# The weights of three of eight experts loaded within the last attention batch, gate and up interleaved by expert

### Which function is being tuned?

```python
h = _L0_tok_ref(x, ...)                          # keep 262 of 375 rows of each of 32 batches, by score
h = h + _L0_attn_ref(_layernorm(h), ...)         # 12 heads, mixed before and after the softmax
h = h + _L0_ffn_ref(_layernorm(h), ...)          # the part that the change acts on:

logits = (xf @ router_w.T)                       # 8384 rows, 8 experts
top_logits, top_idx = jax.lax.top_k(logits, 2)
top_w = jax.nn.softmax(top_logits, axis=-1)
for e in range(E):                               # E = 8, hidden width 768, C = 192
    w_e = jnp.sum(top_w * (top_idx == e), axis=-1)
    h = jax.nn.silu(xf @ Wg[e].T) * (xf @ Wu[e].T)
    out = out + h @ Wd[e].T * w_e[:, None]
```

### Which lines change?

Gate and up of one expert are joined in HBM (`WguT`) and in SBUF, where `wgu` is now `[128, 3 * E, 2, F]`: an expert is one block of 3 tiles, each with gate beside up, and comes with one DMA instead of two. The allocations of the first stage are reordered, so that the first three experts' blocks lie over tensors that are last used early in the last batch. SyncE loads these three within the body of batch 31, ahead of its store of batch 30; the other five are loaded in `heads_over`. ScalarE rounds the three at step PROJ (9) of the last body instead of two at step N2T (18), and VectorE splits three instead of two at step PROJ + 3. TensorE's operand in `gate_up` is addressed by tile instead of by column.

```diff
+FIRST = 3
 ...
+        wq = alloc(att, "wq", ...)          # these eleven now come first
+        early, hnT, hn, x_in, qs, q_full, tokp, gw, parts, xr = ...
         pT = alloc(att, "pT", [TILE, 3, H, KEEP])
         qh = alloc(att, "qh", [128, 4, RT * ROWS], F32R)
         kT = alloc(att, "kT", [128, 2 * 4 * KEEP], F32R)
 ...
-        wgu = alloc(ffn, "wgu", [128, 2, 3 * E * F], F32R)
+        wgu = alloc(ffn, "wgu", [128, 3 * E, 2, F], F32R)
 ...
+            def load_weights(experts):
+                for e in experts:
+                    src = WguT[:, e * 4 * F:(e + 1) * 4 * F].rearrange("p (j w f) -> p j w f", j=2, w=2)
+                    sp.dma_start(raw[:, 3 * e + 1:3 * e + 3, :, :], src).then_inc(raw_loaded[e], 16)
+            def first_experts():
+                sp.wait_ge(dots_ready, B)
+                sp.wait_ge(place_ready, B)
+                sp.wait_ge(hnT_psum, B)
+                sp.wait_ge(v_psum, B)
+                sp.wait_ge(v_ready, B)
+                sp.wait_ge(q_full_ready, 2 * NG * B)
+                sp.wait_ge(qh_hi, 2 * NG * B)
+                sp.wait_ge(qh_lo, 2 * NG * B)
+                load_weights(range(0, FIRST))
 ...
+                if b == B - 1:
+                    first_experts()
                 if prev:
                     store(b - 1)
 ...
-            def load_weights(experts):
-                for e in experts:
-                    for k in range(2):
-                        src = (WgT, WuT)[k][:, e * 2 * F:(e + 1) * 2 * F].rearrange("p (j f) -> p j f", j=2)
-                        sp.dma_start(raw3[k][:, 1:3, e, :], src).then_inc(raw_loaded[k][e], 16)
 ...
-                load_weights(range(0, E // 2))
+                load_weights(range(FIRST, E))
             batches_ahead(sp, body, heads_over)
-            load_weights(range(E // 2, E))
             sp.dma_start(wd[:], WdT).then_inc(wd_loaded, 16)
 ...
-            batches(act, body, {N2T: lambda: round_weights((0, 1)), ROUTE + 3: lambda: round_weights((2,))})
+            batches(act, body, {PROJ: lambda: round_weights(range(0, FIRST)), ROUTE + 3: lambda: round_weights((FIRST,))})
 ...
-            round_weights(range(3, E))
+            round_weights(range(FIRST + 1, E))
 ...
-                    ins = pe.matmul(bank[k][:, 0:2 * PF].rearrange("p (w f) -> p w f", w=2), xT,
-                                    wgu[:, :, bass.ds(at * F + tile * E * F + k * PF, PF)],
+                    ins = pe.matmul(bank[k][:, 0:2 * PF].rearrange("p (x w f) -> p x w f", x=1, w=2), xT,
+                                    wgu[:, bass.ds(at * 3 + tile, 1), :, k * PF:(k + 1) * PF],
 ...
-            batches(dve, body, {PROJ + 3: lambda: split((0, 1))})
+            batches(dve, body, {PROJ + 3: lambda: split(range(0, FIRST))})
 ...
-            split((2, 3))
+            split(range(FIRST, FIRST + 2))
 ...
-            split(range(4, E))
+            split(range(FIRST + 2, E))
```

More of the change, by code:

```diff
@@ L101, with build @@
 PF = F // PARTS
+FIRST = 3
 BLANKS = SLOTS // 128 ** 2
 PAIRS = TILES // 2 + 1
-def build(nc, x, tok, early_w, late_w, WgT, WuT, WdT, out, xs, who, n_rows):
+def build(nc, x, tok, early_w, late_w, WguT, WdT, out, xs, who, n_rows):
     outer = ExitStack()
@@ L151, in build @@
         att = ExitStack()
+        wq = alloc(att, "wq", [128, 4, 2 * DUP + C], F32R)
+        early = alloc(att, "early", [128, sum(EARLY.values())])
+        hnT = alloc(att, "hnT", [128, 3, KEEP], F32R)
+        hn = alloc(att, "hn", [TILE, 3, DUP])
+        x_in = alloc(att, "x_in", [TILE, 3, XW])
+        qs = alloc(att, "qs", [128, 2, QP])
+        q_full = alloc(att, "q_full", [128, Q_RING, 2, GW])
+        tokp = alloc(att, "tokp", [NP, sum(TOK.values())])
+        gw = alloc(att, "gw", [NP, C])
+        parts = alloc(att, "parts", [NP, TPP, C])
+        xr = alloc(att, "xr", [NP, X_RING, TPP, XW])
         pT = alloc(att, "pT", [TILE, 3, H, KEEP])
@@ L155, in build @@
         kT = alloc(att, "kT", [128, 2 * 4 * KEEP], F32R)
-        q_full = alloc(att, "q_full", [128, Q_RING, 2, GW])
-        wq = alloc(att, "wq", [128, 4, 2 * DUP + C], F32R)
-        early = alloc(att, "early", [128, sum(EARLY.values())])
         w_raw = early[:, columns(EARLY, "w_raw")].rearrange("p (j c) -> p j c", j=2)
@@ L163, in build @@
         wz = alloc(att, "wz", [128, Z_RING, ROWS])
[L164 to L167, removed]
         nobody = alloc(att, "nobody", [128, 128, 2], U32)
         blank = alloc(att, "blank", [128, DUP])
-        xr = alloc(att, "xr", [NP, X_RING, TPP, XW])
-        tokp = alloc(att, "tokp", [NP, sum(TOK.values())])
-        gw = alloc(att, "gw", [NP, C])
         c0 = alloc(att, "c0", [NP, 1])
@@ L178, in build @@
         junk = alloc(att, "junk", [NP, 2, N])
-        parts = alloc(att, "parts", [NP, TPP, C])
         dots = alloc(att, "dots", [NP, X_RING, TPP])
@@ L242, in build @@
         ffn = ExitStack()
-        wgu = alloc(ffn, "wgu", [128, 2, 3 * E * F], F32R)
-        wg, wu = wgu[:, 0, :], wgu[:, 1, :]
+        wgu = alloc(ffn, "wgu", [128, 3 * E, 2, F], F32R)
         wd = alloc(ffn, "wd", [128, E * (F // 128) * C])
@@ L259, in build @@
         yo = alloc(ffn, "yo", [128, 2, C])
-        w3 = [w.rearrange("p (j e f) -> p j e f", j=3, e=E) for w in (wg, wu)]
-        raw3 = [w.bitcast(F32) for w in w3]
+        raw = wgu.bitcast(F32)
         ffn.close()
@@ L301, in build @@
         wd_loaded = sem("wd_loaded")
-        raw_loaded = [[sem(f"{name}_loaded{e}") for e in range(E)] for name in ("gate", "up")]
+        raw_loaded = [sem(f"raw_loaded{e}") for e in range(E)]
         first_hi, rest_hi = sem("first_hi"), sem("rest_hi")
@@ L903, in round_weights @@
                     for k in range(2):
-                        act.wait_ge(raw_loaded[k][e], 16)
-                        nc.scalar.activation(w3[k][:, 0, e, :], raw3[k][:, 1, e, :], ACT.Copy).then_inc(first_hi, 1)
+                        act.wait_ge(raw_loaded[e], 16)
+                        nc.scalar.activation(wgu[:, 3 * e, k, :], raw[:, 3 * e + 1, k, :], ACT.Copy).then_inc(first_hi, 1)
                         wait(act, rest_split, 2 * e + k - 1)
-                        nc.scalar.activation(hh[:, k, :].bitcast(F32R), raw3[k][:, 2, e, :], ACT.Copy, scale=sign[:, 0:1]).then_inc(rest_hi, 1)
-            batches(act, body, {N2T: lambda: round_weights((0, 1)), ROUTE + 3: lambda: round_weights((2,))})
+                        nc.scalar.activation(hh[:, k, :].bitcast(F32R), raw[:, 3 * e + 2, k, :], ACT.Copy, scale=sign[:, 0:1]).then_inc(rest_hi, 1)
+            batches(act, body, {PROJ: lambda: round_weights(range(0, FIRST)), ROUTE + 3: lambda: round_weights((FIRST,))})
             act.wait_ge(ed_ready, B)
             act.sem_inc(att_over, 1)
-            round_weights(range(3, E))
+            round_weights(range(FIRST + 1, E))
             act.wait_ge(att_over, 4)
@@ L1510, in split @@
                         dve.wait_ge(first_hi, 2 * e + k + 1)
-                        dve.tensor_tensor(w3[k][:, 1, e, :], raw3[k][:, 1, e, :], raw3[k][:, 0, e, :], ALU.subtract).then_inc(first_split, 1)
+                        dve.tensor_tensor(wgu[:, 3 * e + 1, k, :], raw[:, 3 * e + 1, k, :], raw[:, 3 * e, k, :], ALU.subtract).then_inc(first_split, 1)
                         dve.wait_ge(rest_hi, 2 * e + k + 1)
-                        dve.scalar_tensor_tensor(out=w3[k][:, 2, e, :], in0=raw3[k][:, 2, e, :], scalar=kept[:, 0:1], in1=hh[:, k, :],
+                        dve.scalar_tensor_tensor(out=wgu[:, 3 * e + 2, k, :], in0=raw[:, 3 * e + 2, k, :], scalar=kept[:, 0:1], in1=hh[:, k, :],
                                                  op0=ALU.mult, op1=ALU.add).then_inc(rest_split, 1)
-            batches(dve, body, {PROJ + 3: lambda: split((0, 1))})
+            batches(dve, body, {PROJ + 3: lambda: split(range(0, FIRST))})
             dve.wait_ge(slots_ready, B)
@@ L1593, in up @@
         last = rows[CA:C]
-        return np.stack([rows[0:CA], np.concatenate([last, last])], axis=2).reshape(128, -1)
+        return np.stack([rows[0:CA], np.concatenate([last, last])], axis=2)
     down = np.ascontiguousarray(np.transpose(np.asarray(L0_ffn_Wd).reshape(E, C, F // 128, 128), (3, 0, 2, 1))).reshape(128, -1)
@@ L1622 @@
         "late_w": np.concatenate([late[n].reshape(128, -1) for n in LATE], axis=1),
-        "WgT": up(L0_ffn_Wg), "WuT": up(L0_ffn_Wu), "WdT": down,
+        "WguT": np.stack([up(L0_ffn_Wg), up(L0_ffn_Wu)], axis=3).reshape(128, -1), "WdT": down,
     }
```

### What did one profiled run look like?

One profiled execution on the slowest core, in us unless ns is written; L12 is line 12 of the kernel. 1 busy time (PEld: TensorE's weight loads), 2 busy tenths in 40 slices (PEclk: granted clock), 3 DMA queues, 4 the chain that ended last, 5 costly groups with the idle time before them and its releaser, 6 DMA issues. The chain is left out here.

```text
span 2581.6 us, 70479 instructions
## 1 busy us (share of the span) xinstructions
PE 2448.7 (95%) x21633; PEld 2259.9 (88%) x21634; DVE 1577.6 (61%) x5307; ACT 1673.2 (65%) x4906; POOL 1630.7 (63%) x1871
## 2 busy tenths in 40 slices
PE   1999999999999999999999999379999999999998
PEld 1899999999999999999999999268888888888887
DVE  6687887878788788778788775623333333333332
ACT  2888888888888888888888887533333333333332
POOL 4667777777777787777777764334444444444443
PEclk9999999999999999999999999689999999999999
DMA  2111111111111111111211101732222222222222
GB/s 61 45 28 37 33 28 36 33 28 36 34 27 35 35 25 36 36 25 35 37 25 29 30 13 23 209 95 36 37 36 38 36 36 37 36 37 36 36 37 30
DMA packets 124205, 101.75 MB, mean 39 GB/s; under 512 B 48310, under 2 KB 113014, under 8 KB 123827
## 3 DMA queue, kind: packets, MB, share of 16 engines
q0 software_dynamic: 41856, 41.42, 9.7%
q1 hardware_dynamic: 82098, 57.12, 9.6%
HBM read 59.15 MB, written 39.05 MB: 38 GB/s over the span
## 5 line engine op out<-in xcount | busy, mean ns | idle before, releaser
L1003 PE MATMUL bank<-kT,qh 128*120 128x262 f32 x4320 | 733.9, 300 | 4.6 <-DVE qh L1282 2.9
L1014 PE MATMUL bank<-wz,prob 121*88 121x120 f32 x5184 | 667.9, 264 | 2.6 <-ACT pT L845 2.5
L1003 PEld LDWEIGHTS bank<-kT,qh 128*120 128x120 f32 x4320 | 570.1, 184 | 31.3 <-issue 31.1
L1014 PEld LDWEIGHTS bank<-wz,prob 121*88 121x88 f32 x5184 | 594.0, 157 | 3.5 <-issue 2.8
L642 POOL TENSOR_TENSOR q_full<-qs,late 128x840 f32<-128x840 f32 (+1 forms) x256 | 466.0, 1841 | 129.8 <-DVE idc L1404 89.1
L845 ACT ACTIVATE pT<-bank 88x360 f32<-88x360 f32 (+1 forms) x864 | 400.5, 464 | 213.5 <-PE bank L1014 206.5
L1306 DVE TENSOR_REDUCE nmax<-bank 120x1 f32<-120x262 f32 x864 | 369.7, 428 | 249.6 <-PE bank L1003 232.6
L925 ACT ACTIVATE sg<-bank 128x256 f32<-128x256 f32 x414 | 158.8, 384 | 522.1 <-PE bank L1150 522.1
L1150 PE MATMUL bank<-wgu,x_hi 128*128 x1242 | 464.5, 428 | 1.5 <-DVE x_lo L1548 1.4
L831 ACT ACTIVATE prob<-bank,nmax 120x262 f32<-120x262 f32 x864 | 404.0, 468 | 40.3 <-DVE nmax L1306 37.3
L758 POOL DMA_INDIRECT out<-yo,to_row x138 | 221.1, 1602 | 330.7 <-DVE yo L1561 301.0
(11 more groups left out here) (171 smaller groups left out, 3347.3 us busy)
## 6 DMA issues: line engine op xcount, KB each, us to landing
xr<-x SPq DMA_DIRECT2D x32, 281.2 KB
wgu<-WgT SPq DMA_DIRECT2D x8, 768.0 KB, 12.5
wgu<-WuT SPq DMA_DIRECT2D x8, 768.0 KB, 15.2
wd<-WdT SPq DMA_DIRECT2D x1, 4608.0 KB, 30.5
x_in<-xs SPq DMA_DIRECT2D x32, 133.4 KB
x_res<-xs SPq DMA_DIRECT2D x32, 132.0 KB
out<-hres SPq DMA_DIRECT2D x32, 132.0 KB
n_rows<-n SPq DMA_DIRECT2D x32, 132.0 KB
```

The costliest lines, as they stand in the source:

```text
L1003: ins = pe.matmul(score_bank(r)[0:ROWS, 0:KEEP], qh[:, q, ROWS * r:ROWS * r + ROWS], kT[:, (4 * odd + k) * KEEP:(4 * odd + k + 1) * KEEP], ...
L1014: ins = pe.matmul(turned_bank(b, r)[0:TILE, H * n * t:H * n * (t + 1)].rearrange("p (h q) -> p h q", h=H), prob[0:ROWS + 1, (b * RT + r) % ...
```

### How long did it take before?

| what | value |
|---|---|
| time, median of 3 runs | 2580.61 us (2580.07 to 2581.04) |
| profiled execution, own time | 2583.36 us |
| its span in the profile | 2581.6 us |
| mean granted TensorE clock | 0.985 |
| PE busy | 2448.7 us (95%) |
| DVE / ACT / POOL busy | 1577.6 / 1673.2 / 1630.7 us |
| read from HBM / written | 59.15 MB / 39.05 MB |

### Did it help?

Change in run time: -0.42%.

| what | before | after |
|---|---|---|
| time, median | 2580.61 us (6 runs, 2580.07 to 2581.4) | 2570.07 us (6 runs, 2568.64 to 2572.48) |
| profiled execution, own time | 2583.36 us | 2569.5 us |
| its span | 2581.6 us | 2567.7 us |
| mean granted TensorE clock | 0.985 | 0.989 |
| DVE / ACT / POOL busy | 1577.6 / 1673.2 / 1630.7 us | 1576.6 / 1674.7 / 1635.0 us |

The ratio is 0.9958, with a 95% interval of 0.9948 to 0.9969: the kernel is faster by 10.5 us, 0.4%. The forecast was 2564.5 us, with a range of 2558.5 to 2571 us.

The account below looks back on a forecast made before the run. The prediction took the gap between the stages to be bound by DMA, the slot table's read waiting behind all weights. Its sum was 2580.6 - 16.2 = 2564.4 us; it forecast 2564.5 us, 2558.5 to 2571 us in 8 cases of 10.

Parts of the forecast that it names:

- The main mechanism: Gap between the stages: DMA-bound, slot table's read behind all weights; moving 4.7 MB into batch 31 takes out 16.2 us.
- The feared cost of the addressing: `gate_up`, second stage: register work adding 0.2 us to each of 138 saturated tiles would add 27.6 us, ending at 2592 us.
- counted nothing for loading there: Batch 31: TensorE saturated, DMA nearly idle, nothing waits soon for the queued store and residual load; cost counted as nothing.
- It was to be empty near 1675 us: DMA queue in the gap: empty and slot table read back near 1675 us, TensorE starting 4.0 us of gathering later.
- The first three experts' splits fit into VectorE's wait for normalization and routing.: VectorE in the gap: three early splits fit its wait, leaving five after the routing table, ending near 1673.4 us.
- The prediction's second limit: Gap, close behind the queue: VectorE's five remaining splits end near 1673.4 us; the last slots' scatter isn't made shorter.
- the base of the sum: Whole kernel: the 16.2 us of the gap were subtracted from 2580.6 us, giving 2564.4 us.

### Why was the prediction right, and where it was too low?

**The main mechanism was right.** The prediction had the gap between the stages bound by one DMA queue, and the change taking three experts' 4.7 MB out of it. The main cause of the measured outcome is this early load, with the rounding and splits that go with it: the read of the slot table, which had waited 18.21 us behind the weights, waited 1.78 us, TensorE's second stage starts 13.45 us earlier (1681.65 instead of 1695.10 us), the stages on both sides are as long as they were, and the kernel is 10.5 us faster (2580.61 to 2570.07 us). With the new layout but the loads, rounding and splits in the old order, the kernel took 2582.58 us beside 2583.07 us, no difference, so joined transfers and addressing have no part in it. The feared cost of the addressing (0.2 us for each of 138 tiles) isn't there: the second stage takes 886.0 us, before 886.5 us. The forecast was 5.6 us too low, and the result lies 0.9 us inside the upper end of its range.

**Nothing was paid in batch 31.** The prediction counted nothing for loading there. The DMA engines moved 334 GB/s in a stretch with TensorE busy for 10.00 of 10 us, and the gap's first weight load came at the same time (1627.32 us, before 1627.31 us).

**The queue emptied somewhat earlier than forecast, and was then no longer the limit.** It was to be empty near 1675 us, and the slot table read back at that time; the down weights (`wd`), its last large load, landed at about 1672.7 us, but the last scatter of slots only at 1674.6 us, and the table's read behind it at 1677.5 us.

**The step that failed is "The first three experts' splits fit into VectorE's wait for normalization and routing."** They fit into VectorE's own time, but GpSimd normalizes in that time, and it was slowed: the normalization took 12.6 us instead of 8.9 us, and 6.0 us where the splits of these experts were left out. Everything behind it moved: the five remaining experts' splits began at 1658.6 us instead of 1655.0 us and ended at 1677.0 us, where the prediction had 1673.4 us, and the last scatter of slots was issued at 1664.7 us instead of 1661.1 us. TensorE started at 1681.65 us, where the prediction had 1679 us.

By the Trainium skill, SBUF — State Buffer, section "Who interferes with whom", a VectorE instruction with two SBUF inputs contends with a GpSimd instruction that reads SBUF. The trace agrees: GpSimd's first operation of the normalization (`ve`, 88x3) took 0.94 us beside a split, 0.25 us without one, and each split has two inputs in SBUF.

**The prediction's second limit was there, but as two that stand level.** It named VectorE's last split and the scatter of slots as "close". In the changed kernel the table's read, behind the scatter, landed 50.2 us after the gap's first weight load, and the last split ended after 49.7 us; `wd` had landed after 45.4 us. Neither of two alterations helped alone:

- With the early splits left out, slots and remaining splits came 6.7 us earlier. But `wd` was issued later and landed after 49.9 us, the table's read waited 9.76 us behind it, and the gap stayed at 54.2 us (54.3 and 53.7 us in the changed kernel).
- With only an eighth of `wd` loaded, the last scatter landed in 4.25 us instead of 9.87 us. But GpSimd's copy of the first row numbers lasted until the last split, and the gap was 53.6 us.

With both done the gap fell to 46.9 us and the kernel took 2561.94 us, 6.9 us less than the changed one on the same chip (2568.82 us). So with the small `wd`, leaving out the early splits took 6.7 us off the gap, and with the whole of it nothing. The 3.7 us that the normalization lost can't be called the cause of the missing microseconds by itself.

**The other part of the miss is the base of the sum.** The prediction took 16.2 us off the median, 2580.61 us, but read them in a profiled execution that took 2583.36 us, 2.75 us longer. From that execution's own time the sum is 2567.2 us, and the changed kernel's profiled execution took 2569.5 us. That is 2.3 us more: TensorE started 2.75 us behind 1678.9 us (1695.1 less 16.2), and the second stage was 0.45 us shorter. The 5.6 us between forecast and result are thus 2.75 us of base, these 2.3 us, and 0.6 us by which that execution lay below its median. Why the first profiled execution took longer than the median isn't shown. A second one took 1.07 us less and started the second stage 1.14 us earlier, so between these two the difference lay in the gap; but the median of the kernel before was 2583.07 us on one chip and 2580.38 us on another, so a difference of that size can also be one of chips. For the median itself there is no trace.

What stays open: why a store took so long to issue when the early splits were left out. In that run a store of `n_rows` came sooner behind the weights and took 10.21 us to issue, and `wd`, behind it, was issued 5.7 us later, counted from the gap's first weight load; with `wd` cut down as well the store took 5.61 us. Whether another order of that store and the weight loads would keep `wd` early wasn't tried.

### What carries over to other kernels?

Work moved into an engine's idle time isn't free when another engine is working on the path at that moment: look at what GpSimd does while VectorE gets new two-input work. When one queue bounds a gap, compute where each of the next limits ends; here two lay within 1 us of each other and a third 4.8 us before them, and an alteration that moved one also moved another, so that nothing was gained until two were made. And subtract what a trace shows from the time of that same execution; its distance from the median is a term of its own.

### What did the runs show of the hardware?

- GpSimd can be held over several VectorE instructions in a row. A copy of 128x1 that takes 0.19 us lasted 4.65 us, over the last five back-to-back operations of the splits, and ended 0.05 us after the last; in another kernel it took 2.9 us and again ended with the last split.
- An indirect DMA from GpSimd, the last scatter of 8-byte slots, landed 8.5 to 11.1 us after its issue in six profiles where the load of `wd` kept the DMA engines busy. Where only an eighth of `wd` was loaded it took 4.25 us, issued behind the landing of that eighth, and 6.37 us, issued while it was on its way. VectorE was splitting in all of them. Here the splits slow GpSimd's copies and arithmetic, and the transfers slow its scatters.
